# A two-way Mamba2 layer with a rounded linear layer behind it: first tiles in halves, tokens normalised on VectorE, weights laid out by transfer, time steps with weights standing, a centred tail

## The chip, the cores and the metric

The kernel runs on the 8 cores of one Trainium2 chip, with no traffic between them. Each core has TensorE (PE), VectorE (DVE), ScalarE (ACT), GpSimd (POOL) and a queue for transfers (SP). The metric is the device time in microseconds of the slowest core.

## The reference

x has the shape [2, 2048, 256]. The layer is x + mamba(norm(x)), and then x + ffn(norm(x)):

```python
def mamba2(x, W_in, conv_w, conv_b, dt_bias, A_log, Dskip, norm_w, W_out):
    z, xBC, dt = split(x @ W_in.T)                # 512, 512+128+128, 8 columns
    xBC = silu(depthwise_causal_conv(xBC, conv_w, conv_b))     # 4 taps
    xs, B, C = split(xBC)
    dt = softplus(dt + dt_bias); A = -exp(A_log)  # 8 heads of 64
    y = ssd(xs * dt, dt * A, B, C) + Dskip * xs   # chunks of 128 tokens, state 128
    y = y * silu(z)
    y = y * rsqrt(mean(y*y) + EPS) * norm_w
    return y @ W_out.T
x = x + mamba2(ln(x), forward weights) + mamba2(ln(x)[:, ::-1], reverse weights)[:, ::-1]
x = x + fp6(ln(x)) @ fp6(weight).T + bias         # blocks of 32 share a scale amax/7.5
```

ln is (x - mean) / sqrt(var + 1e-5). fp6 divides a block by its scale, rounds to the nearest value of a 6-bit grid (ties down), and multiplies by the scale again.

## The kernel before, in words

Four cores share one row of 2048 tokens; each owns a segment of 512 and writes its output. For the state that comes in at its two ends a core also computes, for the three other segments, the projection, the conv and the state that they leave ("light": 5 column tiles of 128 each, where its own segment has 6 and the gate z besides). Segments are numbered 0 to 3, the own one is 3. No data is exchanged.

The stages: `statistics`, `group_shift` and `normalise` make the normalised tokens (GpSimd writes them), `turn_xn` transposes two tiles of 128 tokens, and `take_hi` (ScalarE) and `take_lo` (VectorE) split the result into a rounded part and its rest, as `weight_high` and `weight_low` do with the weights. `products` (line 574) then makes every projection from three products for each half of the 256 inputs: high by high, rest by high, high by rest, six matmuls of 512 columns. There are 21 `project_x` in four banks, four `project_z`, and four `project_dt` (line 633), in which the tokens are the standing weights and the 16 or 8 columns of W_in for dt stream: 16 matmuls a segment. `take_x`, `center`, `tap0_mul` (ScalarE), `tap1`, `tap2` and a fourth of the `tap0` (VectorE) and `tap0_add` (GpSimd) are the conv of one column tile; a bank is free again after tap2. `soften` (15 steps on VectorE) is the softplus, `sum_later` prepares `cumulate`, which makes all running sums on TensorE and from which the decays follow.

`turn_lx`, `weigh`, `light_state` build the states of the light segments in one bank (taken by `first_state` on ScalarE, then `take_state` on VectorE). Then eight chunks n = 0 to 7 (four forward, four backward) run through `front_x`, `front_e`, `decays`, `make_m`, `diag_t`, `diag_m`, `from_state`, `to_state` and `make_y`; `gate`, `square`, `rms_pow`, `make_u` finish a chunk. The tail is one pass for each of four output tiles i: `turn_u`, `out_proj`, `x2_sum`, `x2_stats`, `x2_aggr`, `tail_var`, `tail_pow`, `round_norm`, eight more `round_` steps on VectorE, `dequant_mul` on GpSimd, `turn_qd`, `ffn`, `tail_out`.

What sets the order: the strings of `ORDER` (line 103) list, for each engine, its steps one by one; a step's number is how often its name has come before. An engine does its list strictly in order, and each step waits at its start for the semaphores of what it reads and of the buffers that it overwrites. So a step that waits holds back everything behind it in its list. The transfers are all issued by SP (line 533), in the order in which they stand; the third segment takes the buffer of the first and is issued behind the second `turn_xn`. At the start TensorE runs 22 matmuls on zeros (`WARM_UPS`, line 827).

## Time and profile before

| | us |
|---|---|
| median of 3 runs (lowest, highest) | 162.35 (161.97, 162.75) |
| the profiled execution's own time | 162.32 |
| its span (slowest core; the eight: 156.4 to 159.8) | 159.8 |
| busy: PE, DVE, ACT, POOL | 142.3, 124.1, 104.6, 98.5 |

A span runs from the first to the last instruction of a core. Below, "start, length" are microseconds from the start of the span. A row with x4 stands for four instructions in a row, and its length covers them all. PEclk is the granted clock of TensorE as a share of 2.4 GHz. A matmul's end is modelled: the time that one costs in a dense row is the distance from one start to the next. TensorE's idle time shows as missing busy time in the table of stretches; the words behind "<-" say what ended a wait.

### The profile page before, as it was taken

How to read it: one execution, taken by the hardware profiler on the slowest of the kernel's cores; microseconds unless marked ns; L12 is line 12 of the kernel's file. 1: busy time of each engine (PE TensorE's matmuls, PEld its weight loads, DVE VectorE, ACT ScalarE, POOL GpSimd, SP SyncE). 2: the span in 40 equal slices, each digit the busy share in tenths (PEclk: the TensorE clock that was granted, in tenths of full speed). 3: DMA queues.
4: the chain of work that ended last, by engine and by line, in shares of the span. 5: the costliest groups of instructions: out<-in, count | busy, mean ns of one | idle time of the engine just before them, and what ended most of it. 6: DMA issues, size and time to landing. Idle time of an engine off the chain costs nothing.

```text
span 159.8 us, 2704 instructions; the slowest of 8 cores (156.4 to 159.8 us)
## 1 busy us (share of the span) xinstructions
PE 142.3 (89%) x808; PEld 106.1 (66%) x808; DVE 124.1 (78%) x268; ACT 104.6 (66%) x165; POOL 98.5 (62%) x125
## 2 busy tenths in 40 slices
PE   7957499999999979999999999999999999984473
PEld 2335378989887747865656677876976778962341
DVE  1445738999999999939387999997566798499962
ACT  3064927999999999997979972489984522410010
POOL 1664986899754100189353669797897975765251
PEclk9999659999999999999999999999999999999879
DMA  5899920000000000000000000000000000000011
GB/s 141 180 277 314 348 121 4 2 0 2 2 0 0 4 2 0 0 0 0 0 4 0 0 4 0 2 0 4 2 0 0 0 4 0 0 2 0 2 63 68
DMA packets 3262, 6.21 MB, mean 39 GB/s; under 512 B 560, under 2 KB 1840, under 8 KB 3248
## 3 DMA queue, kind: packets, MB, share of 16 engines
q1 hardware_dynamic: 3248, 6.04, 12.5%
q8 instruction: 6, 0.10, 0.2%
q14 instruction: 8, 0.07, 0.1%
HBM read 5.52 MB, written 0.52 MB: 38 GB/s over the span
## 4 chain that ended last, share of the span: by engine, by line
PE 73%; issue 10%; DVE 6%; POOL 6%; ACT 4%; DVEq 0%; POOLq 0%; ACTq 0%
PE bank L574 19%; PE bank L775 9%; PE bank L699 7%; PE bank L827 5%; PE bank L751 4%; PE bank L759 3%; PE bank L600 3%; PE bank L767 2%; PE bank L690 2%; PE bank L738 2%; PE bank L724 2%; PE bank L639 2%; PE bank L741 2%; PE bank L733 2%; PE bank L637 2%
## 5 line engine op out<-in xcount | busy, mean ns | idle before, releaser
L574 PE MATMUL bank<-xnh,wih 128*128 128x512 f32 x42 | 18.8, 448 | 3.7 <-DVE xnl L891 2.0
L1425 POOL TENSOR_TENSOR space_o<-space_o,tap 128x512 f32<-128x512 f32 x11 | 14.5, 1331 | 7.6 <-DVE space_o L983 4.2
L574 PE MATMUL bank<-xnh,wil 128*128 128x512 f32 x42 | 17.3, 412 | 0.0
L574 PE MATMUL bank<-xnl,wih 128*128 128x512 f32 x42 | 17.3, 411 | 0.0
L775 PEld LDWEIGHTS bank<-space_x,space_a 128*128 128x128 f32 x128 | 15.3, 192 | 2.6 <-issue 2.3
L1252 ACT ACTIVATE bank<-bank,cb 128x512 f32<-128x512 f32 x21 | 15.7, 753 | 0.2
L775 PE MATMUL bank<-space_x,space_a 128*128 128x64 f32 x128 | 15.2, 272 | 0.0
L1012 DVE TENSOR_TENSOR space_x<-bank,wl 128x512 f32<-128x512 f32 x12 | 8.2, 689 | 6.9 <-PE bank L699 6.3
L983 DVE SCALAR_TENSOR_TENSOR bank<-space_a,cb,bank 128x512 f32<-128x512 f32 x18 | 13.1, 747 | 0.5 <-ACT bank L1252 0.5
L574 PEld LDWEIGHTS bank<-xnh,wih 128*128 128x128 f32 x42 | 8.5, 202 | 6.5 <-issue 3.0
L1307 ACT ACTIVATE space_a<-bank 128x512 f32<-128x512 f32 x16 | 9.0, 593 | 5.7 <-PE bank L741 5.6
L1425 POOL TENSOR_TENSOR space_b<-space_b,tap 128x512 f32<-128x512 f32 x8 | 10.3, 1294 | 3.8 <-ACT tap L1266 3.8
L699 PE MATMUL bank<-space_x,btl 128*128 128x512 f32 x24 | 11.6, 599 | 0.2 <-DVE st L1020 0.2
L1226 ACT ACTIVATE space_a<-bank 128x512 f32<-128x512 f32 x15 | 8.9, 604 | 4.0 <-PE bank L574 3.9
L1445 POOL TENSOR_TENSOR space_a<-space_a,sz 128x512 f32<-128x512 f32 x8 | 10.6, 1330 | 0.2
L983 DVE SCALAR_TENSOR_TENSOR space_o<-rawo,cb,space_o 128x512 f32<-128x512 f32 x15 | 10.8, 765 | 0.0
L1313 ACT ACTIVATE space_n<-space_a 128x512 f32<-128x512 f32 x8 | 5.0, 626 | 8.7 <-POOL space_a L1445 8.7
L1037 DVE SCALAR_TENSOR_TENSOR space_a<-space_a,bank 128x1024 f32<-128x1024 f32 x8 | 9.7, 1210 | 0.0
L574 PEld LDWEIGHTS bank<-xnl,wih 128*128 128x128 f32 x42 | 8.3, 198 | 2.1
L574 PEld LDWEIGHTS bank<-xnh,wil 128*128 128x128 f32 x42 | 8.5, 202 | 1.3
L1401 POOL CAST pc<-cs 128x64 bf16<-128x64 f32 x1 | 0.2, 237 | 14.7 <-DVE cs L967 14.7
L827 PE MATMUL bank<-tap 128*128 128x512 bf16 x22 | 7.9, 542 | 1.2 <-DVE tap L1169 1.2
(204 smaller groups left out, 419.6 us busy)
## 6 DMA issues: line engine op xcount, KB each, us to landing
space_x<-x_light SPq DMA_DIRECT2D x2, 512.0 KB, 9.2
space_o<-w_in_t SPq DMA_DIRECT2D x2, 384.0 KB, 6.5
cb<-cblock SPq DMA_DIRECT2D x1, 640.0 KB, 10.5
space_x<-x_light SPq DMA_DIRECT2D x2, 256.0 KB, 3.2
space_o<-w_in_t SPq DMA_DIRECT2D x1, 512.0 KB, 8.9
xo<-x_own SPq DMA_DIRECT2D x1, 512.0 KB, 10.8
wo<-w_out_t SPq DMA_DIRECT2D x1, 512.0 KB, 9.6
out<-space_a SPq DMA_DIRECT2D x4, 128.0 KB, 1.8
```

Of the source, the lines that this page charges most:

```text
L574: done = pe.matmul(place, left[a](kk), right[b](kk), start=(at == 0), stop=(at == len(pairs) - 1))
L699: pe.matmul(state_bank[:], btl[:, s % 2, t, :], xd[:, i % 2, :], start=(t == 0), stop=(t == Q - 1)).then_inc(light_done, 1)
L775: last = pe.matmul(yd_bank[:, h * HD:(h + 1) * HD], ee[:, n % 2, h * P:(h + 1) * P], xd[:, n % 2, h * HD:(h + 1) * HD], start=False, stop= ...
L827: pe.matmul(wide_bank[:], zeros[:, 0:P], zeros, start=True, stop=True)
L983: v.scalar_tensor_tensor(sum_out(k, which), raw_of(k, shift_of(k, which)), tap_weight(k, which), sum_in(k), ALU.mult, ALU.add).then_inc(do ...
L1012: v.tensor_tensor(heads(xd[:, i % 2, :]), heads(x_bank(i)[:]), over_heads(wl[:, i * HEADS:(i + 1) * HEADS]), ALU.mult).then_inc(lx_taken, 1)
L1037: v.scalar_tensor_tensor(heads(ee[:, n % 2, :], P), heads(ee[:, n % 2, :], P), 1.0, g_bank[:, cols].unsqueeze(1).to_broadcast([P, HEADS, P ...
L1226: a.activation(to, proj_bank(k)[:], ACT.Copy).then_inc(x_taken, 1)
L1252: a.activation(proj_bank(k)[:], proj_bank(k)[:], ACT.Identity, scale=tap_weight(k, PAD), bias=c("conv_b", k, 1)).then_inc(act_center_made, 1)
L1307: a.activation(ee[:, n % 2, half * DI:(half + 1) * DI], e_bank(half)[:], ACT.Exp).then_inc(e_taken, 1)
L1425: g_.tensor_tensor(conv_of(k), conv_of(k), tap[:, i % 2, :], ALU.add).then_inc(pool_conv_done, 1)
L1445: g_.tensor_tensor(yy[:, n % 2, :], yy[:, n % 2, :], sz[:, chunk(n), :], ALU.mult).then_inc(gated, 1)
```

## The change

Ten edits go together, with a new `ORDER` for all four engines.

1. The first four column tiles of segment 0 are projected in two halves of 256 columns: `project_half` needs only the first `take_lo`, `project_x` 0 to 3 do the other half.
2. `normalise` of the four tiles of segment 0 moves from GpSimd to VectorE (`dve_normalise`); the addition of EPS moves into `statistics`.
3. The input weights lie piece by piece in DRAM, so that every piece is one contiguous row per partition (2 KB and 4 KB for the first two, which were 2 x 1.5 KB each), and the first one is issued ahead of the second half of segment 0. Five cuts instead of four are split into high and rest, two of them on VectorE.
4. `project_dt` holds the weights (one set of 128 columns, zeros but for the 16 of its segment) and streams the 512 tokens: 4 matmuls a segment, all segments into one bank. `take_dtT` copies the bank, `turn_dt` transposes it four times.
5. `keep_warm`: three matmuls on zeros, at six places, four of them ahead of the tail; 19 warm-ups instead of 22.
6. Tail: `own_rows` adds the tokens in the bank by a product with the identity, and `x2_sum` goes; `x2_stats` and the rounding read the bank, `take_x2` (ScalarE) copies it for the bias.
7. `round_mean` subtracts the mean only; the scale is found on these centred values, and `round_back` multiplies it by the power, which is no longer waited for before the rounding.
8. The last dequantisation is done on VectorE (`dequant_last`).
9. In the new order project_x 20 and one more project_z stand behind `cumulate`, turn_u 1 ahead of the last diag_m, decays 7 behind square 5, and x2_stats 0 to round_exp 0 ahead of make_y 7.
10. `first_state` stands behind take_x 20, center 20 and silu_light 2.

```diff
-W_CUTS = ((XC, XC + JX // 2 * P), (XC + JX // 2 * P, DC), (ZC, XC), (DC, NPROJ))
+DT_ROWS = 32
+DT_AT = (PARTS - 1) * DT_ROWS
+W_CUTS = ((XC, XC + 2 * P), (XC + 2 * P, XC + 4 * P), (XC + 4 * P, DC), (ZC, XC), (DC, NPROJ))
+HALVED = 4
+W_PIECES = ((XC, XC + 2 * P), (XC + 2 * P, DC), (ZC, XC), (DC, NPROJ))
+ON_DVE = {(0, 0), (0, 1), (0, 2), (0, 3)}
...
+            sy.dma_start(wi[:, 0:piece_at(1)], w_in_t[:, 0:piece_at(1)]).then_inc(wi_loaded[0], 16)
             sy.dma_start(xl[:, 0, Q // 2:], x_light[:, 0, Q // 2:]).then_inc(light_loaded[0], 16)
-            for cut in (0, 1):
-                lo, hi = W_CUTS[cut]
-                sy.dma_start(wi[:, :, lo:hi], w_in_t[:, :, lo:hi]).then_inc(wi_loaded[cut], 16)
+            sy.dma_start(wi[:, piece_at(1):piece_at(2)], w_in_t[:, piece_at(1):piece_at(2)]).then_inc(wi_loaded[1], 16)
...
+            def keep_warm(i):
+                after_holder(wide_bank)
+                for _ in range(3):
+                    pe.matmul(wide_bank[:], zeros[:, 0:P], zeros, start=True, stop=True)
...
+            def project_half(i):
+                split(i // 2)
+                pe.wait_ge(lo_taken, 1)
+                take(proj_bank(i), *bank_left(i))
+                products(proj_bank(i)[:, 0:SEG // 2], weight_parts(XC + i * P, P), normed_parts(0, slice(0, SEG // 2)))
...
             def project_dt(g):
+                lo = DT_AT - g * DT_ROWS
+                pairs = [(kk, one) for one in (xnh, xnl) for kk in range(KD)]
+                for at, (kk, one) in enumerate(pairs):
+                    last = pe.matmul(dt_bank[:], wdt[:, kk, lo:lo + P], one[:, g % 2, kk, :],
+                                     start=(g == 0 and at == 0), stop=(g == PARTS - 1 and at == len(pairs) - 1),
+                                     skip_group_check=True)
+                last.then_inc(dt_projected, 1)
...
+            def own_rows(i):
+                pe.wait_ge(own_loaded, 16)
+                take(sum_bank(i), x2_summed, i + 1)
+                pe.matmul(sum_bank(i)[:, 0:DM], ident, xo[:, chunk(Q + i), :], start=True, stop=False, skip_group_check=True)
...
+            def dve_normalise(i):
+                g, t = sorted(ON_DVE)[i]
+                dve.wait_ge(rstd_made, group_of(g, t) + 1)
+                v.tensor_scalar(normed(g, t), tile_of(g, t), mv[:, t, 0:1], rstd[:, t:t + 1],
+                                ALU.subtract, ALU.mult).then_inc(dve_normed, 1)
...
-            def round_norm(i):
-                dve.wait_ge(trs_made, i + 1)
+            def round_mean(i):
+                dve.wait_ge(mean2_made, i + 1)
                 need(dve, qx_made, i - 1)
-                v.tensor_scalar(xn2[:, i % 2, :], x2[:, i % 2, :], tmv[:, i % 2, 0:1], trs[:, i % 2, :],
-                                ALU.subtract, ALU.mult).then_inc(xn2_made, 1)
+                v.tensor_scalar(xn2[:, i % 2, :], sum_bank(i)[:, 0:DM], tmv[:, i % 2, 0:1], None,
+                                ALU.subtract).then_inc(xn2_made, 1)
...
+            def take_x2(i):
+                act.wait_ge(xn2_made, i + 1)
+                need(act, x2_biased, i - 1)
+                a.activation(x2[:, i % 2, :], sum_bank(i)[:, 0:DM], ACT.Copy).then_inc(x2_summed, 1)
```

## Rows read from the trace of the kernel before

**Rows 1.** Spans and mean granted clock by core.

```profile
core 5: 159.8 us, clock 0.968
...
core 6: 156.4 us, clock 0.989
```

**Rows 2.** Busy time by stretch, core 5; columns in the first line.

```profile
core 5: us, PE busy (x) PEld busy (x) DVE busy (x) ACT busy (x) POOL busy (x), PEclk, DMA share, GB/s
15.60:18.30 2.70, 0.00 (x0) 0.00 (x0) 1.28 (x3) 2.67 (x5) 2.32 (x5) 0.84 0.96 342
18.30:24.00 5.70, 5.64 (x18) 4.70 (x19) 2.88 (x5) 2.61 (x6) 4.93 (x6) 0.50 0.49 185
29.40:47.70 18.30, 18.22 (x119) 16.11 (x118) 18.27 (x43) 17.78 (x30) 15.33 (x18) 1.00 0.00 1
86.00:100.00 14.00, 14.00 (x95) 10.00 (x94) 14.00 (x21) 9.92 (x16) 9.83 (x9) 1.00 0.00 1
144.90:157.60 12.70, 6.91 (x26) 4.41 (x24) 10.13 (x36) 1.53 (x4) 5.54 (x9) 0.87 0.07 23
```

**Rows 3.** In order of time, core 5, then core 6: start, length, what.

```profile
23.53 0.69 DVE L891 TENSOR_TENSOR xnl<-bank,xnh 128x512 fp32r<-128x512 f32 x1 [2.72 <-ACT xnh L1199]
...
65.18 0.43 PE L658 MATMUL bank<-asb,cb 128*128 128x96 f32 x2
...
20.64 0.69 DVE L891 TENSOR_TENSOR xnl<-bank,xnh 128x512 fp32r<-128x512 f32 x1 [0.69 <-ACT xnh L1199]
...
61.73 0.43 PE L658 MATMUL bank<-asb,cb 128*128 128x96 f32 x2
```

**Rows 4.** In order of time, the head, core 5.

```profile
8.68 0.38 PE L827 MATMUL bank<-tap 128*128 128x512 bf16 x1
...
8.90 0.60 PE L600 MATMUL bank<-cb,space_x 128*128 128x128 f32 x4
...
10.03 0.84 ACT L1185 ACTIVATE wih<-space_o 128x768 fp32r<-128x768 f32 x1
...
12.47 0.47 PE L574 MATMUL bank<-xnh,wih 128*128 128x512 f32 x1 [2.05 <-DVE xnl L891]
```

**Rows 5.** VectorE: two rows in order of time; two groups by shape.

```profile
13.73 1.41 DVE L868 BATCH_NORM_STATS2 stats<-space_x 128x6 f32<-128x256 f32 x4 [1.40 <-DMA space_x<-x_light]
...
86.30 3.39 DVE L983 SCALAR_TENSOR_TENSOR space_o<-rawo,cb,space_o 128x512 f32<-128x512 f32 x5
...
L1088 DVE TENSOR_SCALAR space_b<-space_b,tmv,trs 128x256 f32<-128x256 f32 x4 | 1.6, 398 | 1.9 <-POOL trs L1480 1.8
...
L1099 DVE TENSOR_SCALAR scl<-amax 128x8 f32<-128x8 f32 x4 | 0.7, 166 | 0.0
```

**Rows 6.** In order of time, TensorE: two projections, project_dt 1, the next.

```profile
31.57 0.48 PE L574 MATMUL bank<-xnh,wih 128*128 128x512 f32 x1
...
34.46 0.17 PE L637 MATMUL bank<-wdt,xnh 128*128 128x16 f32 x1
...
36.16 0.48 PE L574 MATMUL bank<-xnh,wih 128*128 128x512 f32 x1
```

**Rows 7.** Issue of the third segment; issues by line: KB, median us to landing.

```profile
10.45 0.33 SPq L549 DMA_DIRECT2D space_x<-x_light  x1
...
space_x<-x_light SPq DMA_DIRECT2D x2, 512.0 KB, 9.2
```

**Rows 8.** In order of time, from the last diag_m to the tail, core 5.

```profile
130.40 1.04 PE L789 MATMUL bank<-cb,space_b 128*128 128x128 f32 x8
...
132.57 1.89 PE L798 MATMUL bank<-wo,space_a 128*128 128x256 f32 x8
...
134.30 1.89 PE L775 MATMUL bank<-space_x,space_a 128*128 128x64 f32 x16
...
145.70 0.42 DVE L1072 TENSOR_TENSOR space_b<-bank,xo 128x256 f32<-128x256 f32 x1
...
154.92 0.44 PE L805 MATMUL bank<-cb,space_a 128*128 128x128 f32 x2 [0.54 <-POOL space_a L1485]
```

**Rows 9.** In order of time, ScalarE: first_state.

```profile
75.01 1.27 ACT L1286 ACTIVATE st<-bank,cb 128x512 f32<-128x512 f32 x2 [0.52 <-PE bank L699]
```

More of the change, by code:

```diff
@@ new lines @@
+        project_half project_x turn_xn turn_xn project_x project_x keep_warm project_x turn_xn project_dt
+        turn_xn keep_warm project_dt project_x project_x project_x turn_xn turn_lb turn_xn project_dt turn_xn
+        project_dt project_x turn_dt project_x project_halo project_x turn_lx turn_weights project_x project_x
+        project_x project_x keep_warm turn_lx project_x project_x turn_lb project_x cumulate project_x
+        project_z project_z project_z turn_lx turn_lx light_state light_state light_state light_state turn_lx
@@ L248, in cut, with piece_at, raw_weights @@
             return flat.rearrange(f"p ({' '.join(names)}) -> p {' '.join(names)}", **sizes), at + n
+        def piece_at(n):
+            return sum(KD * (hi - lo) for lo, hi in W_PIECES[:n])
+        def raw_weights(lo, hi):
+            n, (first, end) = next((n, one) for n, one in enumerate(W_PIECES) if one[0] <= lo and hi <= one[1])
+            flat = wi[:, piece_at(n):piece_at(n + 1)]
+            return flat.rearrange("p (k c) -> p k c", k=KD)[:, :, lo - first:hi - first]
         xl, _ = cut(space_x, 0, 2, Q, DM)
@@ L409, in groups_before, with group_of, normed_up_to @@
             return sum(s < g for s, _ in GROUPS)
+        def group_of(g, t):
+            return next(n for n, (s, tiles) in enumerate(GROUPS) if s == g and t in tiles)
+        def normed_up_to(eng, g, t):
+            tiles = [(s, u) for s in range(PARTS) for u in range(TILES[s]) if (s, u) < (g, t)]
+            need(eng, dve_normed, sum(one in ON_DVE for one in tiles))
+            need(eng, xn_ready, sum(one not in ON_DVE for one in tiles))
         def tile_of(g, t):
```

288 lines of the change are left out of this document (159 added, 129 removed).

## Prediction

> **What bounds the kernel now.** I read the spans of all cores first, then the busy time by stretches, the order in time where two cores differ, the chain of waits, and the costs by shape. The slowest core is 5 with 159.8 us; core 6 does the same work in 156.4 us [rows 1]. The profiled execution took 162.32 us by its own clock, so 2.5 us lie around the span; the median of the timed runs is 162.35 us, 0.03 us away, and I take the two as one.
>
> The stretches show three regimes [rows 2]. From 15.6 to 18.3 us TensorE runs nothing: it has projected two tiles, and the next step in its list needs tokens of the second segment. From 18.3 to 24 us it runs at a granted clock of 0.50, which is 1.2 GHz instead of 2.4. From 29.4 to 47.7 us VectorE is busy for 18.27 of 18.30 us and ScalarE for 17.78: the conv taps are the bound, TensorE only keeps up. From 86 to 100 us TensorE and VectorE are both full, and the chain of waits goes through TensorE almost alone up to the last diag_m. From 144.9 us to the end nobody is full except VectorE, which rounds four tiles.
>
> Does early time come back at the end? Two cores answer it. The second low part of segment 1 (take_lo 3) starts at 23.53 us on core 5 and at 20.64 on core 6, which was not throttled there; cumulate starts at 65.18 and at 61.73; the spans differ by 3.4 [rows 1, 3]. So what is won before VectorE is full is passed on almost whole. That is my lever for the sum.
>
> **The head.** Now the first matmul starts at 12.47 us, behind weight_high 1, which starts at 10.03 when its transfer is there, and behind take_lo 1 [rows 4]. After the change the first projection is halved, so it needs only take_lo 0, and VectorE normalises tiles 0 to 3 itself at about 0.40 us each, the price of the same form in round_norm [rows 5], instead of a trip to GpSimd and back. Against it, three weight_high stand before take_hi 0. With the 512 KB piece arriving 1 to 1.5 us earlier than the 10.03 shows, I get weight_high 2 done at 9.5, take_hi 0 at 10.0, take_lo 0 at 10.7, first matmul at 10.8. Four whole projections at 1.44 us each (two of them between 31.57 and 34.46 [rows 6]) fill TensorE until 16.4 us, where it used to stop at 15.5.
>
> **What is late next.** Not TensorE: in VectorE's new list statistics 3 stands ahead of take_lo 2 and 3, and it needs the third segment. Its transfer is issued at 10.45 and lands 9.2 us later, 19.65 [rows 7]. It is issued after the second turn_xn, which I expect some 0.4 us earlier, so 19.2; statistics of four tiles take 1.41 us [rows 5] and 0.36 for the aggregates, 1.8 with the hand-over, the two take_lo 1.2: take_lo 3 ends at 22.2 us. On core 5 it ends at 24.2 with statistics 3 still to do. PE idles from 16.4 to about 17.5, and again before project_x 5, some 3 us in all.
>
> One rule of the Trainium skill speaks against the new layout of the transfers: "DMA: Bandwidth & Descriptors", Specifications, says that rows of 512 B and more already reach line rate, and the old weight rows are 1.5 KB. By it the rows of 2 and 4 KB bring nothing, the third segment lands at 19.65 as now, and the sum below would end at 157.0 instead of 156.6. The rows here can't decide it.
>
> **To cumulate.** Between the end of take_lo 3 and the last sum_later VectorE needed 40.8 us on core 5 (24.2 to 65.0, cumulate follows at 65.18 [rows 3]). The new list has one statistics and four taps fewer in that stretch: 1.8 + 4 x 0.68 = 4.4 us (five taps in a row took 3.39 [rows 5]). 22.2 + 40.8 - 4.4 = 58.6; half a microsecond of VectorE's waits of before goes with it: cumulate at 58.4, 6.8 us earlier. TensorE can follow: project_dt with the weights standing is 4 matmuls of 512 columns, 4 x 0.24 = 0.95 us, against 1.70 now (34.46 to 36.16 [rows 6]); four of them save 3.0 and turn_dt gives 0.44 back; keep_warm costs 3 x 0.22 us a time (from one warm-up matmul at 8.68 to what follows at 8.90 [rows 4]), four times before the tail, 2.6. Its own work to cumulate would allow 55. ScalarE gets take_dtT and loses one take_x and one take_z: nothing. Its lead from the head is about the same 6 us, and I don't count on more.
>
> **From cumulate to the last diag_m** TensorE is the bound and gets more to do, because work was moved behind cumulate: one project_x and one project_z (2.9), own_rows 0 (a 128x256 product, 1.73/4 = 0.43 by the four of out_proj between 132.57 and 134.30), and turn_u 1, now ahead of the last diag_m (1.04 busy for turn_u 0, 0.9 in a dense row) [rows 8]. Sum 4.2 us. Now this stretch is 136.0 - 65.2 = 70.8 us; then 75.0. Last diag_m ends at 58.4 + 75.0 = 133.4, 2.6 us earlier. For unseen waits I add nothing, though there are two thin places: own_rows 0 needs decays 7, which now stands behind square 5, and light_state 4 needs first_state, which now stands behind take_x 20 and silu_light 2; by my times each has 0 to 1.5 us to spare. Bounds of this term: 0 and 3 us of waits.
>
> **The tail.** The last diag_m starts at 134.30 and its 16 products take 1.73 in a dense row, so it ends at 136.03. From there to turn_qd 3 (154.92) it takes 18.9 us [rows 8]. VectorE sets it: the last x2_sum starts at 145.70, 9.7 us behind the last diag_m, and it hardly rests from there on. Removed: four x2_sum (own_rows adds in PSUM), at a pitch of 0.34, 1.4 us. Added: four round_back at the price of round_scale, 0.17 each [rows 5], 0.6 us. The last dequantisation on VectorE, at the 0.35 of its neighbours, replaces one on GpSimd with two hand-overs, 0.3 won. The rounding starts from the centred values and doesn't wait for the power on GpSimd (VectorE was idle 1.8 us for it in all [rows 5]). And nine steps of tile 0 (2.3 us) stand ahead of make_y 7, in a time in which VectorE has room, since out_proj 0 ends 3.9 us before the last diag_m. From the last x2_stats VectorE then has 23 steps up to turn_qd 3, 6.3 us by those pitches, where 9.2 us pass now from x2_sum 3 (154.92 - 145.70). Stringing the lists together by those pitches gives x2_stats 3 at 9.3 us behind the last diag_m and turn_qd 3 at 15.7. I take 3.1 us won; bounds 1 (only the removed steps, idle time stays) and 4. The two last ffn and tail_out 3 follow as now.
>
> **Sum.** 2.6 + 3.1 = 5.7 us: span 159.8 - 5.7 = 154.1, time 162.3 - 5.7 = **156.6 us**. A measured difference under 0.5% (0.8 us) I would not tell from none.
>
> **Rivals.**
> (a) The head's lead is smaller: the throttle still hits between 16 and 24 us, since TensorE has two waits there, or the third segment lands late. For: the clock fell after such a stop on core 5. Against: only 18.3 to 24 was costly, and VectorE now has a backlog then. Price: cumulate at 60.5 to 61.7 as on core 6, so 2.1 to 3.3 us less: 158.7 to 159.9 us.
> (b) The tail's gain is 1 us instead of 3.1, because VectorE stands at x2_stats waiting for out_proj, whose list position is behind turn_u and own_rows. For: each out_proj needs ScalarE's take_uT, behind a square and now a take_x2. Time 158.7.
> (c) Thin places in TensorE's stretch cost 3 us: 159.6. For: ScalarE's squares wait for GpSimd's gates. Against: the gate has less ahead of it now.
> (d) Slower. ScalarE, not VectorE, is the bound up to light_state 4: its work there isn't reduced, it was busy for 97% from 29.4 to 47.7, and first_state started at 75.01 [rows 9]. TensorE's queue stands at light_state 4 until it is done. I expect it done at 71.3; it decides against the change from 5.7 us later, 77.0 (76.3 now, and TensorE has 2.7 us more to do behind that point than before). If ScalarE brings no lead at all and loses a further microsecond and a half to the new order, first_state ends at 78 and the time is 163.3 us.
> (e) The change trades places only: head gain eaten by the 4.2 us of moved work, tail at its lower bound: 161.5 to 163.
>
> **How the numbers follow.** Forecast 0.50 (its own range 155.2 to 157.8), (a) 0.15, (b) 0.12, (c) 0.07, (e) 0.07, (d) 0.09. The likeliest is 156.6. Faster by over 0.5%: 0.84; within: 0.07; slower: 0.09. The range 153.8 to 160.3 takes in the forecast with the upper bound of the tail and a better landing of the transfers (2.8 us more) below, and (a), (b), (c) above; it leaves out (d) and (e) and a little of both ends.
>
> **What would show it.** First projection of TensorE at 10.8 us (right: 10.3 to 11.5) and no stretch with clock 0.50 behind 18 us on the slowest core; take_lo 3 at its end by 22.2; cumulate at 58.4 (57.5 to 60); the last diag_m at its end at 133.4; from there to turn_qd 3 under 16.5 us. The forecast is wrong if cumulate comes after 61, which would mean that ScalarE or the transfers set the stage, or if TensorE shows idle time between cumulate and the last diag_m of over 1.5 us, or if VectorE has gaps over 1 us behind out_proj 3.

## The result, and the profile after

The changed kernel took **162.93 us** (median of 20 runs, 161.65 to 178.87) against 161.95 us (160.43 to 163.08, 20 runs). A ratio leaves out the executions over 1.5% above the fastest of their kernel and those with one die over 1% longer than the other at a lower clock, here five of the changed kernel's 20: three with one die at a granted clock of 0.82, and two of 163.17 and 164.09 us. The ratio is **1.006, 95% interval 1.0033 to 1.0087**: slower by 0.6%, just outside what I had called no change, though the interval begins inside it. The forecast was 156.6 us, with a range up to 160.3. It was wrong, in size and in sign.

The profiled execution took 162.56 us. Its spans and its granted clock by stretch, the slowest core first:

```profile
core 1: 160.8 us, clock 0.989
core 3: 158.6 us, clock 1.000
...
12.50:16.00 3.50, 3.27 (x14) 2.60 (x15) 2.20 (x5) 0.60 (x1) 0.00 (x0) 0.55 0.99 297
16.00:24.00 8.00, 7.56 (x58) 6.73 (x56) 6.54 (x24) 7.01 (x13) 5.65 (x7) 1.00 0.71 238
29.40:47.70 18.30, 16.45 (x84) 12.34 (x83) 18.23 (x49) 16.32 (x25) 13.96 (x15) 1.00 0.00 1
100.00:115.00 15.00, 14.78 (x112) 11.11 (x111) 11.99 (x17) 10.98 (x17) 13.79 (x15) 1.00 0.01 2
115.00:130.00 15.00, 15.00 (x104) 10.90 (x103) 12.64 (x17) 9.77 (x19) 14.59 (x17) 1.00 0.00 0
```

(Columns of the stretches as in [rows 2]: length, then busy time and count of PE, PEld, DVE, ACT, POOL, the clock, DMA share, GB/s.) The 0.50 clock is gone from 18 to 24 us, as forecast, but it has moved to 12.5 to 16 us, into the first projections. VectorE is full from 29.4 to 47.7 us as in [rows 2]. GpSimd, not named in my forecast of the late stage, is busy for 14.59 of 15 us from 115 us on.

Since the cores differ by what happens in their first 24 us, I compare milestones as medians over the eight cores of one profile each, before and after, each worked out from the start and end of that step on every core:

| step (us) | before | after | difference | forecast of it |
|---|---|---|---|---|
| first projection starts | 11.99 | 12.98 | +1.0 | -1.7 |
| take_lo 3 ends | 21.86 | 24.07 | +2.2 | -2.0 |
| take_lo 3 to cumulate | 40.3 | 38.6 | -1.7 | -4.9 |
| cumulate to the end of the last diag_m | 71.0 | 75.4 | +4.4 | +4.2 |
| from there to turn_qd 3 | 18.7 | 16.3 | -2.4 | -3.1 |
| turn_qd 3 to the last tail_out | 2.67 | 2.63 | 0.0 | 0 |

(Medians of stretches don't add up exactly.) Two of the rows have to be read together: about 1.9 us of the +2.2 at take_lo 3 is statistics 3, which stood behind take_lo 3 before and stands ahead of it now (20.74 to 22.68 us on core 0). The first tap begins only 0.4 us later, at 17.38 instead of 16.97. The same work is then missing from the next stretch, and the forecast knew that.

The median core's end is 1.97 us later in this execution, the timed slowest cores only about 1 us: before the change the slowest core stood 3.0 us behind the median at cumulate ([rows 3]: 65.18, median 62.16), after it 1.2 (core 2: 63.90 against 62.67).

The head of core 1 in order of time (start, duration, engine, line, what it writes and reads, idle time ahead and its releaser):

```profile
4.10 0.75 DVE L935 BATCH_NORM_STATS2 stats<-space_x 128x6 f32<-128x256 f32 x2 [2.98 <-DMA space_x<-x_light]
8.53 0.75 DVE L935 BATCH_NORM_STATS2 stats<-space_x 128x6 f32<-128x256 f32 x2 [1.70 <-DMA space_x<-x_light]
9.95 1.15 ACT L1273 ACTIVATE wih<-space_o 128x512 fp32r<-128x512 f32 x2 [1.88 <-DMA space_o<-w_in_t]
10.89 1.69 DVE L957 TENSOR_SCALAR space_x<-space_x,mv,rstd 128x256 f32<-128x256 f32 x2 [0.60 <-POOL rstd L1476]
11.17 1.26 POOL L1454 TENSOR_TENSOR wil<-space_o,wih 128x512 fp32r<-128x512 f32 x1 [0.31 <-ACT wih L1273]
12.51 0.68 DVE L969 TENSOR_TENSOR xnl<-bank,xnh 128x512 fp32r<-128x512 f32 x1
12.73 1.09 PE L644 MATMUL bank<-cb,space_x 128*128 128x128 f32 x4 [4.75 <-DVE space_x L957]
13.61 1.49 PE L611 MATMUL bank<-idle 128*128 128x512 bf16 x3
13.85 0.33 SPq L583 DMA_DIRECT2D space_x<-x_light  x1
14.53 0.78 PE L618 MATMUL bank<-xnh,wih 128*128 128x256 f32 x1
16.86 0.60 ACT L1314 ACTIVATE space_a<-bank 128x512 f32<-128x512 f32 x1 [2.41 <-PE bank L618]
18.42 0.76 DVE L1061 SCALAR_TENSOR_TENSOR bank<-space_a,cb,bank 128x512 f32<-128x512 f32 x1 [0.85 <-ACT bank L1344]
```

Read it from the bottom. The first tap (L1061) waits for the centre, that for take_x 0 (L1314), that for both halves of the first channel tile. TensorE's first projection (L618) stands in its list behind the second turn_xn (L644, 4.75 us idle) and a keep_warm (L611, at half clock). The second turn_xn waits for the normalisation of tiles 2 and 3 (L957), and that in the end for their tokens, which the changed kernel issues behind the first weight piece: statistics 1 begins at 8.53 instead of 5.98 (median of before). The third segment's transfer goes with it, 13.85 against 10.45 in [rows 7].

Core 1 has one delay more. Of the 1.69 us of L957 its second instruction took 1.36, from 11.22 to 12.58, beside GpSimd's weight_low from 11.17 to 12.43; on the seven other cores the pair takes 0.73 to 0.74. What that is comes out in the experiments on GpSimd's stalls.

Later milestones of the same core, answering [rows 3, 8 and 9]:

```profile
63.71 0.43 PE L715 MATMUL bank<-asb,cb 128*128 128x96 f32 x2
...
75.96 1.27 ACT L1378 ACTIVATE st<-bank,cb 128x512 f32<-128x512 f32 x2 [0.19 <-PE bank L756]
...
137.20 1.90 PE L832 MATMUL bank<-space_x,space_a 128*128 128x64 f32 x16
...
148.62 0.42 DVE L1149 BATCH_NORM_STATS2 tst<-bank 128x6 f32<-128x256 f32 x1
...
155.41 0.44 PE L871 MATMUL bank<-cb,space_a 128*128 128x128 f32 x2 [0.33 <-DVE space_a L1219]
```

### The profile page after: what moved, and what is told of

The parts are those of the page before. It is cut to its first block, busy times and chain, and to the rows that moved or that the text cites. A ratio compares the mean times of both kernels' runs of the same rounds, so it can differ in the third digit from the quotient of the medians.

```text
span 160.8 us, 2741 instructions; the slowest of 8 cores (158.6 to 160.8 us)
## 1 busy us (share of the span) xinstructions
PE 142.2 (88%) x811; PEld 103.6 (64%) x811; DVE 129.7 (81%) x277; ACT 107.1 (67%) x171; POOL 95.5 (59%) x116
## 4 chain that ended last, share of the span: by engine, by line
PE 34%; issue 10%; POOL 10%; DVE 7%; DVEq 0%; POOLq 0%
PE bank L756 7%; PE bank L618 5%; PE bank L832 4%; POOL space_a L1540 4%; PE bank L747 3%; PE bank L808 2%; PE bank L816 2%; PE bank L795 2%; PE bank L798 2%; PE bank L790 2%; POOL rr L1551 1%; PE bank L781 1%; POOL space_x L1527 1%; POOL space_n L1534 1%; PE bank L824 1%
## 5 line engine op out<-in xcount | busy, mean ns | idle before, releaser
L618 PE MATMUL bank<-xnh,wih 128*128 128x512 f32 (+1 forms) x50 | 19.5, 390 | 3.9 <-issue 1.4
L618 PE MATMUL bank<-xnh,wil 128*128 128x512 f32 (+1 forms) x50 | 18.1, 361 | 0.0
L618 PE MATMUL bank<-xnl,wih 128*128 128x512 f32 (+1 forms) x50 | 18.0, 361 | 0.0
L1540 POOL TENSOR_TENSOR space_a<-space_a,sz 128x512 f32<-128x512 f32 x8 | 11.2, 1398 | 6.6 <-DVE space_a L1134 6.6
L618 PEld LDWEIGHTS bank<-xnh,wih 128*128 128x128 f32 x50 | 9.7, 194 | 7.8 <-issue 6.8
L1061 DVE SCALAR_TENSOR_TENSOR bank<-space_a,cb,bank 128x512 f32<-128x512 f32 x18 | 12.9, 738 | 1.4 <-ACT bank L1344 1.4
L1476 POOL TENSOR_TENSOR rstd<-vs,mhalf 128x2 f32<-128x2 f32 (+2 forms) x5 | 5.1, 1011 | 14.0 <-DVE vs L942 14.0
L1061 DVE SCALAR_TENSOR_TENSOR space_o<-rawo,cb,space_o 128x512 f32<-128x512 f32 x15 | 11.5, 791 | 0.0
L1314 ACT ACTIVATE space_a<-bank 128x512 f32<-128x512 f32 x15 | 8.8, 596 | 3.2 <-PE bank L618 3.2
L618 PEld LDWEIGHTS bank<-xnl,wih 128*128 128x128 f32 x50 | 9.5, 191 | 1.5
L618 PEld LDWEIGHTS bank<-xnh,wil 128*128 128x128 f32 x50 | 9.7, 193 | 1.0
```

The lines of the kernel that those rows point to most:

```text
L618: done = pe.matmul(place, left[a](kk), right[b](kk), start=(at == 0), stop=(at == len(pairs) - 1))
L1061: v.scalar_tensor_tensor(sum_out(k, which), raw_of(k, shift_of(k, which)), tap_weight(k, which), sum_in(k), ALU.mult, ALU.add).then_inc(do ...
L1314: a.activation(to, proj_bank(k)[:], ACT.Copy).then_inc(x_taken, 1)
L1476: g_.tensor_tensor(rstd[:, cols], vs[:, cols], mhalf[:, cols], ALU.pow).then_inc(rstd_made, 1)
L1540: g_.tensor_tensor(yy[:, n % 2, :], yy[:, n % 2, :], sz[:, chunk(n), :], ALU.mult).then_inc(gated, 1)
```

## The experiments

Ratios are to the kernel before the change, with their 95% interval. "Stage" is the time from the end of take_lo 3 to cumulate, 38.6 us in the changed kernel; it repeats within 0.05 us on seven of the eight cores, so one profile decides there. The head doesn't repeat so well. Ten profiles have the changed kernel's head as it is (the changed kernel's own and nine of those below), and their medians for the end of take_lo 3 lie between 23.3 and 24.4 us, with 23.4 in the middle; the changed kernel's own 24.07 is a late one. The old head gave 21.9 to 22.0 in three. So a difference of under 1 us in the head of one profile decides little.

**The tail alone.** In the kernel before:

```
-  x2_sum: VectorE adds tail_bank + xo;  round_norm: (x2 - mean) * rstd, then amax, scale, ...
+  own_rows: matmul(sum_bank, ident, xo, start=True); out_proj adds to it
+  round_mean: sum_bank - mean, then amax, scale, ...; round_back: scale * rstd; take_x2 on ScalarE
+  dequant_last on VectorE
+  keep_warm twice among the last ffn and turn_qd; GpSimd's steps of the tail in a new order
```

> The kernel before with the changed tail alone: own_rows adds the residual in PSUM, rounding starts from centred values, ScalarE copies x2, the last dequantisation is VectorE's; its head, its projections and everything up to the last diag_m as before. In the two profiles the way from the last diag_m's end to turn_qd 3 took 19.1 us before and 16.5 after (medians of the cores). Theory A (the tail's gain is its own and stands at the end of all paths): the same 2.5 us come off here, 159.4 us, ratio 0.985. Rival B (the tail was only quicker because turn_u 1 and the first steps of tile 0 found room in a longer stretch ahead of it): 1 us or less, ratio 0.994 to 1.0.

Measured **0.9937 (0.99 to 0.9974)**, 160.32 us. From the last diag_m to turn_qd 3 it took 18.1 us (18.7 before, 16.3 in the changed kernel): between these milestones the tail's own worth is 0.6 us of my 3.1. (The 19.1 and 16.5 us of the expectation are these same two, read wrongly.) The stretch from cumulate to the last diag_m grew from 71.0 to 71.5 us, about the price of own_rows 0 in it. The rest of the changed kernel's -2.4 is a shift of the milestone. There x2_stats 0 starts 3.9 us before the last diag_m ends, here 1.7, because out_proj 0 comes earlier against that diag_m and turn_u 1 stands ahead of it, which is counted in the +4.4; from x2_stats 0 to turn_qd 3 it is 20.2 us there and 19.8 here. The time gained 1.0 us and these milestones show only some 0.2 of it: where the rest lies this profile doesn't show.

**The tail in a second order.** `decayed_yo` ahead of x2_stats 0, `make_u` and the last `make_y` ahead of round_scale:

> The kernel before with the changed tail, as in the first run of it (0.9937), but with the last decayed_yo ahead of x2_stats 0 and the last make_y four steps earlier. There the last make_y began 2.4 us behind the last diag_m, and the gate, the square and turn_u 3 with it. Theory A (VectorE's work in the tail, 19.7 us from x2_stats 0 with 0.8 us idle, sets the end): at most 0.8 us is won, ratio 0.989 to 0.994. Rival B (the chain make_y, gate, square, take_uT, out_proj 3 sets it): 2 us are won, ratio 0.981 to 0.985.

Measured **0.989 (0.9853 to 0.9927)**, 159.02 us. It beats both kernels, and the gain is that of theory A. The last make_y, first in the run before and then here, core 0; the last diag_m ended at 134.4 and 134.0 us:

```profile
136.82 0.68 DVE L1081 TENSOR_TENSOR space_a<-bank,space_a 128x512 f32<-128x512 f32 x1
```

```profile
134.35 0.68 DVE L1081 TENSOR_TENSOR space_a<-bank,space_a 128x512 f32<-128x512 f32 x1
```

It comes 2 us earlier against the last diag_m (0.4 us behind it instead of 2.4), yet turn_qd 3 only 0.4 us (medians 151.8 to 151.4). That fits a VectorE list that sets the end; nothing was taken out of that list to show it.

**Order of the transfers.**

```
-  dma(weight piece 0); dma(x_light[0], second half)
+  dma(x_light[0], second half); dma(weight piece 0)
```

> The changed kernel with one edit: the second half of the first segment's tokens is transferred ahead of the first weight piece, as it was before the change. Theory A (VectorE is full from 24 us to cumulate, and starts late because the tokens of tiles 2 and 3 come at 8.3 instead of 6.0 us): statistics 1 at 6.0, second turn_xn at 9.5 instead of 11.6, third segment issued 2 us earlier, no stretch of clock 0.50 behind 12 us, take_lo 3 ends about 1 us earlier, and cumulate and the end follow by 1 us: ratio 0.994 to before the change, against 1.006. Rival B (the weights' transfer sets the head: weight_high 0 and with it take_hi 0 only move later): no gain, ratio 1.003 to 1.010.

Measured 1.003 (0.9996 to 1.0064). Statistics 1 at 6.6 on core 0, second turn_xn at 9.9 (median), first tap 16.2 instead of 17.4, cumulate 61.6, last tail_out 155.9: all some 1.1 us earlier, down to the end. By the milestones that is theory A in its sizes, though five of eight cores still showed 0.50. The ratio is less sure than they are: 1.003 is not theory A's 0.994, and its interval overlaps that of the changed kernel. Measured against the ten profiles with that head and not the one, take_lo 3 came 0.3 us earlier and not 1.1.

```profile
8.86 0.73 DVE L957 TENSOR_SCALAR space_x<-space_x,mv,rstd 128x256 f32<-128x256 f32 x2
...
16.56 0.76 DVE L1061 SCALAR_TENSOR_TENSOR bank<-space_a,cb,bank 128x512 f32<-128x512 f32 x1 [1.65 <-ACT bank L1344]
```

**Order of the head.**

```
 tensor:  -turn_xn turn_xn keep_warm project_half project_x project_half project_x ...
          +turn_xn keep_warm project_half project_half turn_xn project_x project_x ...
 scalar:  -weight_high x3, take_hi x2        +weight_high, take_hi, weight_high x2, take_hi
 vector:  take_lo 0 ahead of dve_normalise 2 and 3
```

> The changed kernel with its head's order altered, transfers untouched: on ScalarE take_hi 0 ahead of the second and third weight_high, on VectorE take_lo 0 ahead of the normalisation of tiles 2 and 3, on TensorE the two half projections that need only the first weight piece ahead of the second turn_xn. Theory A: take_hi 0 at 8.1 instead of 11.0, take_lo 0 at 10.2, first product at 10.8 instead of 13.0, TensorE's pause 8 to 11.6 cut in two so that the clock stays whole; the first conv tap on VectorE comes 1 us earlier, and so does the end: ratio 0.999. Rival B (the first tap waits for take_x 0, whose second half still waits for tiles 2 and 3, and the third segment lands as late as before): the first product moves by 2 us, take_lo 3 by nothing, ratio 1.004 to 1.008.

Measured 1.0046 (1.0014 to 1.0079). The first projection now starts at 10.15 us (median), earlier than I had forecast for the change, and by the milestones it is worth 0.9 us, not 2.8, with the same doubt as above:

```profile
9.96 0.36 PE L618 MATMUL bank<-xnh,wih 128*128 128x256 f32 x1 [1.46 <-DVE xnl L969]
...
14.55 0.60 ACT L1314 ACTIVATE space_a<-bank 128x512 f32<-128x512 f32 x1 [1.86 <-PE bank L618]
...
16.11 0.75 DVE L1061 SCALAR_TENSOR_TENSOR bank<-space_a,cb,bank 128x512 f32<-128x512 f32 x1 [0.30 <-ACT bank L1344]
```

The first half can run early, but take_x 0 needs the second, and that waits for tiles 2 and 3. Six of eight cores kept a clock of 1.00. Both edits together:

> The changed kernel with both repairs of its head together: the second half of the first segment's tokens ahead of the first weight piece, and take_hi 0, take_lo 0 and the two half projections of the first weight piece ahead of what they stood behind. Each alone moved cumulate by 1.1 and 0.9 us (61.6 and 61.8 against 62.7). Theory A (two separate causes of the late first tap, on different chains): they add up, the first tap at 15.2, take_lo 3 ends at 22.2, cumulate at 60.7, ratio 0.997. Rival B (both remove the same wait, the one for tiles 2 and 3, and behind it the third segment's landing or the first weight piece takes over): cumulate at 61.4, ratio 1.002.

Measured 1.0036 (1.0003 to 1.0068), first tap 16.3, cumulate 61.75. They don't add up, as rival B said; but two profiles can't settle that, since c6 below, with this same head, had take_lo 3 at 24.0 us against 23.1 here.

**GpSimd's stalls.** In the changed kernel, core 1 and then core 3:

```profile
26.26 1.27 POOL L1520 TENSOR_TENSOR space_b<-space_b,tap 128x512 f32<-128x512 f32 x1
26.27 1.27 DVE L950 SCALAR_TENSOR_TENSOR shift<-mv,rstd 128x4 f32<-128x4 f32 x1
...
29.78 1.27 POOL L1520 TENSOR_TENSOR space_b<-space_b,tap 128x512 f32<-128x512 f32 x1
30.10 0.99 DVE L1236 TENSOR_SCALAR wscl<-wmax 128x16 f32<-128x16 f32 x1
...
24.00 1.30 POOL L1520 TENSOR_TENSOR space_b<-space_b,tap 128x512 f32<-128x512 f32 x1
25.10 0.21 DVE L950 SCALAR_TENSOR_TENSOR shift<-mv,rstd 128x4 f32<-128x4 f32 x1
```

An instruction on 4 elements a lane lasts exactly until GpSimd's add ends (26.27 + 1.27 = 27.54, 26.26 + 1.27 = 27.53; 30.10 + 0.99 and 29.78 + 1.27, 31.1 and 31.05). On core 3 the add had nearly ended: the stage is 37.53 us there and 38.6 on the seven others. But core 3 was spared nothing, it had paid ahead of the stage. The addition of EPS in statistics 3, which the change moved to VectorE and which takes 0.17 us elsewhere, lasted through two of GpSimd's instructions there, to 22.74 us:

```profile
19.09 2.40 POOL L1454 TENSOR_TENSOR wil<-space_o,wih 128x1024 fp32r<-128x1024 f32 x1
20.91 1.83 DVE L942 TENSOR_SCALAR vs<-mv 128x4 f32<-128x4 f32 x1
21.45 1.26 POOL L1520 TENSOR_TENSOR space_b<-space_b,tap 128x512 f32<-128x512 f32 x1
```

Such stalls sit in the head of every kernel here with the changed head, on other cores each time: a second dve_normalise of 1.35 to 1.5 us instead of 0.41, an EPS addition of up to 2.1 instead of 0.17. The kernels with the old head have none there. They are part of what the change costs there, and no run took them away.

First try, tap0_add 1 on GpSimd behind the third segment's normalisation:

> The changed kernel with one step moved on GpSimd: tap0_add 1 behind the normalisation of the third segment's tokens instead of ahead of it. In the profile of after, group_shift (128x4) on VectorE took 1.27 us on 7 of 8 cores, where it began 0.02 us behind that tap0_add, and 0.16 to 0.21 elsewhere. Theory A (VectorE waits for the GpSimd instruction, and is the bound up to cumulate): group_shift takes 0.16, cumulate comes 1.1 us earlier, the end follows by about 1 us, ratio 0.999 to 1.000 against 1.006. Rival B (another small VectorE instruction meets the next tap0_add instead, or the taps of that conv come late): ratio 1.004 to 1.008, cumulate within 0.3 us of 62.7.

Measured 1.0093 (1.0059 to 1.0128). group_shift took 0.15, but the stage only fell to 38.3 us: ScalarE waited 1.34 us for that late tap0_add on core 0 (up to 2.1 on others), VectorE in turn 0.47 at a take_lo, and the 128x16 instruction (1.01 us) still stalled. Second try, on VectorE's list alone:

```
-  take_lo take_lo tap1 weight_round group_shift tap2 tap1 tap1 tap2 weight_round tap2 tap0 weight_round tap1 statistics
+  take_lo take_lo tap1 weight_round tap2 tap1 group_shift tap1 tap2 tap2 tap0 tap1 weight_round weight_round statistics
```

> The changed kernel with two small VectorE instructions moved in VectorE's list only: group_shift of the third segment two taps later, and the 128x16 scale of the FFN weights (1.00 us where it began beside a tap0_add of GpSimd, 0.17 in the kernel before) two taps later, so that neither begins just behind a GpSimd tap0_add. Theory A (both stalls, 1.1 and 0.8 us, last exactly until GpSimd's two-input instruction ends, and VectorE is the bound): take_lo 3 to cumulate 36.7 to 37.5 us instead of 38.6, on every core, ratio 0.994 to 1.000. Rival B (they meet another instruction of GpSimd, or the normalisation of the third segment, 0.2 us later, holds TensorE): 38.3 or more, ratio 1.004 to 1.008.

Measured **0.997 (0.9926 to 1.0014)**, and a stage of 37.1 us on seven cores (37.7 on the eighth), 1.5 less; rows of GpSimd and VectorE:

```profile
25.73 1.29 POOL L1520 TENSOR_TENSOR space_b<-space_b,tap 128x512 f32<-128x512 f32 x1
27.07 0.16 DVE L950 SCALAR_TENSOR_TENSOR shift<-mv,rstd 128x4 f32<-128x4 f32 x1
30.43 0.35 DVE L1236 TENSOR_SCALAR wscl<-wmax 128x16 f32<-128x16 f32 x1
```

The stage is sure, the ratio less so: it rests on five executions of 12. Six of the others took 162.1 to 162.9 us; with them it would be 1.0025 (0.998 to 1.007), where the changed kernel counted in the same way is at 1.006 (1.003 to 1.009). The span of the median core over all these executions is 157.7 us against 159.5 in the changed kernel, 158.9 in the kernel with ScalarE's centres cut (below) and 157.1 to 157.3 in the kernel before. So the stage's gain is passed on to the end; that it pays back the change's whole loss is not shown.

With both repairs of the head as well:

> The changed kernel with all that was repaired before: tokens of tiles 2 and 3 ahead of the first weight piece, take_hi 0 and the first half projections ahead, and the two small VectorE instructions moved out from behind GpSimd's tap0_add. Alone the head's repair moved cumulate by 0.9 us and the stalls' by 1.5 us on the stage. Theory A (separate stretches, so they add up): take_lo 3 ends at 23.1, cumulate at 60.2, end 2.5 us earlier than in the changed kernel, ratio 0.990. Rival B (with the head earlier the third segment's landing or ScalarE takes over): cumulate at 61.3, ratio 0.997 or more.

Measured **0.9951 (0.9912 to 0.999)**, stage 37.1, cumulate 61.1. Four of eight cores had 0.50 in the head in its profile, and take_lo 3 ended at 24.0, not 23.1. This ratio, too, leaves out executions of 162.58, 162.62 and 163.09 us; with them the mean of its ten is 161.30 us against 161.32 for the kernel before. So the change with its accidents mended can't be told from the kernel before, and it is behind its tail alone.

**Is VectorE the bound of the stage?** Three kernels take work away there. In `one_tap` and in `center`:

```
+  w = 64 if k in (6, 8, 10, 12) else SEG      # taps: only tap1
```

> The changed kernel with four of its conv taps (tap1 of convs 6, 8, 10 and 12, each 128x512 and about 0.67 us in its row) cut to 64 of 512 columns, so part of the conv is left out; nothing else is touched. That takes 4 x 0.58 = 2.3 us of work from VectorE between take_lo 3 and cumulate and none from ScalarE, TensorE, GpSimd or the transfers. Theory A (VectorE is what sets cumulate in the changed kernel, and what is won there is passed on to the end): take_lo 3 to cumulate 36.3 us instead of 38.6, end 2.3 us earlier, ratio 0.992. Rival B (ScalarE, busy 17.9 of 18.3 us in the same stretches, sets the stage as much): less than 1 us won, ratio 1.000 to 1.005.

> The changed kernel with four of ScalarE's centres (convs 6, 8, 10 and 12, 128x512, about 0.65 us each at their pitch) cut to 64 of 512 columns, so part of the conv is left out; VectorE's taps are whole. The same cut in four taps of VectorE (2.0 us of its work) had brought take_lo 3 to cumulate only from 38.6 to 38.2 us. Theory A (ScalarE, not VectorE, sets that stage, rival d of the forecast): 2 us less, 36.6 us, ratio 0.992 to 0.997. Theory B (the two are tied, each waits for the other within the conv chain and for take_hi of the own segment): about 0.4 us less, as for VectorE, ratio 1.002 to 1.005.

> The changed kernel with both cuts, four taps of VectorE and four centres of ScalarE at 64 of 512 columns (part of the conv is left out). Theory B (tied engines): only together do they bring something, take_lo 3 to cumulate 36.8 us or less, ratio 0.990 to 0.996. Theory A (ScalarE alone): no more than the cut of ScalarE alone. Theory C (neither: the chain over GpSimd's normalisation and TensorE's transposes of the later segments sets the stage): 38.0 or more even so.

Ratios 1.0037 (0.9997 to 1.0077), 1.003 (0.9985 to 1.0075) and 1.002 (0.9984 to 1.0056); stages 38.2, 38.6 and 38.2 us. The taps gave up 1.54 us by their rows, 0.4 came through; ScalarE's centres gave nothing. (In the last, three cores were at 37.1.) VectorE, never idle for over 0.4 us in the changed kernel, now waited for a take_hi and a centre:

```profile
39.83 0.69 DVE L969 TENSOR_TENSOR xnl<-bank,xnh 128x512 fp32r<-128x512 f32 x1 [0.47 <-ACT xnh L1288]
...
42.30 0.76 DVE L1062 SCALAR_TENSOR_TENSOR bank<-space_a,cb,bank 128x512 f32<-128x512 f32 x1 [0.26 <-ACT bank L1345]
```

and 0.4 us more (4.25 instead of 3.87) went into the soften steps, each waiting for the one before it. From there I formed a theory of a second chain, over the own segment's tokens, and tested it by moving its start (statistics 4; then also group_rstd 4 and group_shift 4), with the taps cut and whole:

> The changed kernel with the four taps of VectorE cut to 64 columns as before (part of the conv is left out), and statistics 4, of the core's own segment, three steps earlier in VectorE's list (about 1.0 us). So far take_lo 3 to cumulate fell only from 38.6 to 38.2 us by the cut, and from the end of the last statistics to take_dt it took 10.14 to 10.19 us in every variant of the changed kernel, with 1 us of VectorE's or ScalarE's work less in it or not. Theory C (VectorE's work and the chain from statistics 4 over GpSimd's normalisation, the transposes, project_dt and turn_dt to take_dt are both just full): now both are relieved, 37.2 us. Rival D (the 10.15 us are no chain but a coincidence of VectorE's list): 38.2 us as before.

> The changed kernel with statistics 4 three steps earlier alone, all taps whole. Theory C (tied): the chain would allow 1 us, VectorE's work does not, since it is never idle there for more than 0.4 us: 38.2 to 38.6 us from take_lo 3 to cumulate. Rival E (the chain alone sets the stage, VectorE only looks full): 37.6 us.

> The changed kernel with the four taps of VectorE cut to 64 columns (part of the conv is left out), statistics 4 three steps earlier, and now also GpSimd's group_rstd 4 ahead of weight_scale 0 and VectorE's group_shift 4 ahead of constants and take_lo 4. In the last runs statistics 4 alone came earlier, but group_rstd stood behind a tap0_add and a weight_scale of GpSimd and group_shift 4 stayed at 12.1 to 12.3 us behind take_lo 3; from group_shift 4 to take_dt it took 8.3 us in seven variants of the changed kernel alike. Theory C (a chain of 8.3 us from group_shift 4 over the normalisation, transposes, project_dt and turn_dt to take_dt, tied with VectorE's list): group_shift 4 at 11.0, take_dt at 19.3 instead of 20.4, take_lo 3 to cumulate 37.2 us against 38.2 and 38.4. Rival D (no such chain): 38.2 or more.

> The changed kernel with the same three steps moved and all taps whole. Theory C: the chain has 1.1 us to spare now, but VectorE's list is full and keeps 38.3 to 38.6 us from take_lo 3 to cumulate. If the chain alone had been the bound, it would be 37.5 here.

Stages 38.4, 38.8, 38.45 and 39.1 us (one profile each and no ratio; the last on cores 0 to 5). In the third, group_shift 4 started at 11.0 us behind take_lo 3 as wanted, but take_dt at 20.7 as ever. **That theory fell**: the chain does not hold take_dt. In the third run 0.4 us more went into VectorE's small weight_round steps and 0.2 into constants, by their rows. What holds this stage beside VectorE's list I have not settled.

**Is TensorE the bound behind cumulate?**

```
+  project_z 3: one matmul of six
```

> The changed kernel with one of the projections that stand behind cumulate cut short: project_z 3 issues one matmul of six, 1.2 us of TensorE's work (part of the projection is left out). Theory A (TensorE is the bound from cumulate to the last diag_m, so what was moved behind cumulate is paid in full): that stretch takes 74.2 us instead of 75.4, and the end follows. Rival B (GpSimd's decay_state and gate or VectorE's make_m set that stretch): 75.0 or more.

This kernel leaves out five of the six products, 1.2 us. The stretch took 75.4 us, as before the cut: rival B. TensorE, to be seen at 100% there, now simply waits close behind the cut, for a take_state:

```profile
81.24 0.48 PE L680 MATMUL bank<-wih,xnh 128*128 128x512 f32 x1
82.64 1.10 PE L760 MATMUL bank<-space_x,btl 128*128 128x512 f32 x2 [0.92 <-DVE st L1102]
```

So there is slack at this place, where TensorE comes to wait for VectorE. It is not shown for the whole stretch: own_rows 0, put in near its end in b1, lengthened it by about its own length. And from 117 us on the chain of waits of the changed kernel's core 1 leads through GpSimd: gate (L1540), decayed_inputs (L1527), decay_state (L1534), again gate.

```profile
117.93 1.08 POOL space_a L1540
...
119.13 1.04 POOL space_x L1527
...
121.35 1.04 POOL space_n L1534
...
123.29 0.81 POOL space_a L1540
```

**Weights laid out by transfer**, on top of the tail in its second order:

```
-  dma(wi[:, :, lo:hi], w_in_t[:, :, lo:hi])             rows of 1.5 KB
+  dma(wi[:, piece], w_in_t[:, piece])                   rows of 3 KB, the last two pieces in one
```

> The kernel before with the changed tail in its second order (0.989), and with the weights laid out by transfer (rows of 4 KB for the first two pieces instead of 1.5 KB, the last two in one transfer), order of the transfers as before. Theory A (long rows land sooner): weight_high 0 at 7.3 instead of 8.0, first product 0.7 us earlier, ratio 0.985. Rival B (rows of 1.5 KB already go at full rate): weight_high 0 within 0.2 us of 8.0, ratio 0.987 to 0.991.

(The rows are 3 KB for these pieces, not the 4 KB of the expectation.) Measured 0.9876 (0.9827 to 0.9925), weight_high 0 at 8.4 against 7.9 us in the kernel without it, 6.8 us from issue to landing against 6.3: nothing came sooner, rival B. That is the rule of the Trainium skill ("DMA: Bandwidth & Descriptors", Specifications) that the forecast had cited against its own number, and the run agrees with it.

**Filling the pauses of the first matmuls**, same base:

```
-  turn_xn turn_xn project_x
+  turn_xn keep_warm turn_xn keep_warm project_x
```

> The kernel before with the changed tail in its second order (0.989), and with a keep_warm of three matmuls behind each of the first two turn_xn. In the kernel before six of eight cores ran their first projections at a granted clock of 0.50 (12 to 15 or 18 us), behind pauses of TensorE of 1 and 1.5 us, and the two others fell to 0.50 later. Theory A (filling the pauses keeps the clock, and the late cores come early): at most three cores show 0.50 before 24 us, first tap of the median core 0.5 us earlier, ratio 0.984 to 0.987. Rival B (the clock falls even so, or VectorE's start is bound by the transfers): 0.988 to 0.991.

Measured 0.9944 (0.9909 to 0.998), where its base, the second order of the tail, had 0.989: worse by half a per cent, with intervals that overlap; the median core's span grew from 156.3 to 157.3 us. Core 0 with the edit (12 to 15, 15 to 18, 18 to 22 us), then the base:

```profile
12.00:15.00 3.00, 2.98 (x12) 2.08 (x12) 1.69 (x8) 1.29 (x3) 0.82 (x1) 1.00 1.03 310
15.00:18.00 3.00, 0.08 (x1) 0.12 (x2) 1.43 (x3) 2.97 (x7) 2.56 (x5) 0.95 0.93 316
18.00:22.00 4.00, 4.00 (x16) 3.38 (x17) 2.26 (x4) 1.39 (x4) 4.00 (x4) 0.61 0.82 302
```

```profile
12.00:15.00 3.00, 3.00 (x8) 2.35 (x9) 1.68 (x8) 0.21 (x1) 0.88 (x2) 0.50 0.99 299
15.00:18.00 3.00, 2.59 (x8) 1.62 (x7) 1.10 (x3) 2.36 (x5) 2.62 (x5) 0.52 0.98 336
18.00:22.00 4.00, 4.00 (x23) 3.32 (x22) 3.10 (x5) 4.00 (x9) 4.00 (x4) 1.00 0.67 238
```

With a whole clock TensorE is done by 15 us and stands still until 18, the second segment's tokens not being there; then six of eight cores run at 0.50 at the place where it hurts, and take_lo 3 ends 1.1 us later. In the base seven of eight cores fell to 0.50 between 12 and 18 us and the eighth behind 18. (In the kernel before it was five and one, not the expectation's six.) At half clock the first projections just fill the wait.

## Why the prediction was wrong, by its own steps

1. **The lever** ("what is won before VectorE is full is passed on almost whole") held: in c1, c2 and c5 the end moved by about as much as cumulate, in one profile each.
2. **First matmul at 10.8: failed**, 14.53 on core 1, median 12.98. I had priced what the first projection needs (take_lo 0) and not where it stands in TensorE's list, behind a turn_xn and a keep_warm. And I had left out an edit of the diff: the second half of the first segment's tokens is issued behind a weight piece, 2.4 us later at VectorE. The order of the transfers alone moved the end by 1.1 us in its profile (c1), though only 0.3 us is left against the middle of the ten profiles.
3. **And it was the wrong thing to forecast.** With the first projection at 10.15 us (c2) the end came only 0.9 us earlier, or less by the same spread. The first tap decides, and it needs all four tiles.
4. **The clock**: "no 0.50 behind 18 us on the slowest core" came true, but seven of eight cores had it from 12 to 16 us, behind pauses of TensorE of 2.4 to 4.8 us, where before five had it from 12 to 18 and core 5 from 18. Core 3 paused for 2.83 us and kept 1.00. Rival (a) names this; its price of 2.1 to 3.3 us is near the head's miss, in another place.
5. **take_lo 3 at 22.2: failed**, 25.1 on core 1, median 24.07. The third segment's landing was not what was late: VectorE reached statistics 3 without a pause, from taps that had begun late. GpSimd's stalls in the head, which I had not foreseen either, are in it too, on core 1 with 1.0 us.
6. **The stage to cumulate, 36.2 us by the forecast, 38.6 measured: the mis-sized term.** Two stalls behind GpSimd cost 1.5 us of it (c5). I had taken VectorE's small instructions at the durations of [rows 5], as if they did not depend on what GpSimd runs beside them. Of the other 0.9 little is accounted for: 0.17 for the one of the five moved EPS additions that falls in this stretch, and 0.2 each for two more small instructions beside GpSimd's (0.42 instead of 0.23, 0.86 instead of 0.68); the rest is open. (From the kernel before's median stage of 40.3 us the same sum gives 35.9, a miss of 2.7.) That a cut of 1.54 us of taps gives 0.4 shows that striking work off one full engine's list was no safe way to size this term at all. (Two slips of addition are small: 1.8 + 4 x 0.68 is 4.5, not 4.4, and 10.8 + 4 x 1.44 in the head is 16.6, not 16.4.)
7. **+4.2 us behind cumulate**: 75.4 us measured, 75.0 forecast. The number was right; the reason, TensorE as the sole bound, was not shown. d2 speaks against it where it cut, 0.4 us in b1 for it near the end, so the agreement may be luck.
8. **The tail, -3.1**: -2.4 between the milestones, but only 0.6 by itself (b1). What was left I had already paid for in step 7 by moving turn_u 1 ahead; those two steps have to be read together.
9. **The base.** I subtracted from core 5, which [rows 2] shows throttled. By my own terms the median core would have had take_lo 3 0.3 us later (22.2 against 21.86) and in all 2.7 us to gain, not 5.7. Over half of the forecast was the repair of one core's bad luck.
10. **Rivals.** (e), 161.5 to 163 us at 7%, holds the measured 162.93 and comes nearest in its mechanism, a trade of places: the moved work was paid (+4.4) and the head's gain on the slowest core, 1.3 us at cumulate, went into it. Its tail was better than at its lower bound (-2.4). (d) gave 163.3 us, close to the time, but not by its mechanism: first_state ended at 77.2 on core 1, yet light_state 4 did not wait for it. The 7% and the 9% for "slower" were too little for a change that reorders four engines' lists at once.

In one sentence: the forecast failed in its head (take_lo 3 at 22.2, 24.07 in the median), in the stage to cumulate (36.2 us, 38.6 measured, 1.5 of it stalls behind GpSimd) and in the core from which it subtracted, 3.0 us off the median.

## What to carry to other kernels

In a kernel whose four engines are all nearly full, count for each edit what stands *ahead* of the gain in the same engine's list, every moved DMA included; work struck off a full engine's list is worth between nothing and its duration until a run says which. Take the baseline from the median core, and ask separately what the slowest core suffers from. Look over every small VectorE instruction for what GpSimd starts beside it: two moves in one list won 1.5 us of a stage of 38.6.

## What the runs showed of the hardware

A VectorE instruction of 0.15 to 0.17 us lasted 1.27 and 0.99 us when it began during a GpSimd add on two SBUF operands, and ended with it; the same instructions took 0.16 and 0.35 elsewhere, and an addition on 128x4 lasted 1.83 instead of 0.17, through two of GpSimd's instructions in a row. The conv taps, which read one operand from a PSUM bank, kept their 0.7 us beside the same adds, and a reciprocal its 0.24. A tap of the late stage with all its operands in SBUF took 1.43 us instead of 0.67 when it began at 106.79 us on core 0, inside a GpSimd add from 106.40 to 107.67. dve_normalise 2 and 3 took 0.74 us for two on core 0 and 1.69 on core 1. There GpSimd's weight_low had begun 0.05 us ahead of the second of them, which lasted 1.36 us; on core 0 the second had begun 0.12 us ahead of weight_low and kept its 0.41. The Trainium skill ("SBUF — State Buffer", Who interferes with whom) states this as an exclusive lock, held by whichever starts first for its whole instruction, against VectorE instructions with two SBUF inputs or in a two-port mode; the rows agree with it, and the forecast had not used it.

The granted clock fell to 0.50, which is 1.2 GHz, only in matmuls that followed a pause of TensorE, wherever the pause was put, and not behind every pause: one of 2.83 us on core 3 of the changed kernel brought no fall, one of 2.84 on core 5 of the kernel before did. Keeping TensorE busy ahead of one pause moved the fall behind the next. A fall in a stretch that waits for transfers costs little: in the kernel before take_lo 3 ended at 21.3 and 21.8 us on the two cores without one, at 21.3 to 22.4 on the four that had it up to 18 us only, and at 23.6 and 24.2 on the two that had it behind 18.
